# A small transfer inside an attention stage: issued by ScalarE instead of SyncE

### What does this kernel compute?

```python
# relative attention, 16 heads
scores = jnp.einsum('bihd,bjhd->bhij', Q, K) * inv_sqrt_dk
scores = scores + jnp.einsum('bihd,ijd->bhij', Q, rel_k) * inv_sqrt_dk
attn = jax.nn.softmax(scores, axis=-1)
ctx = jnp.einsum('bhij,bjhd->bihd', attn, V) + jnp.einsum('bhij,ijd->bihd', attn, rel_v)
...
# causal attention, 16 heads
att = jnp.einsum('bhqd,bhkd->bhqk', q, k) / jnp.sqrt(jnp.float32(hd))
att = jnp.where(causal, att, -jnp.inf)
att = jax.nn.softmax(att, axis=-1)
y = jnp.einsum('bhqk,bhkd->bhqd', att, v)
```

### What was edited?

The issue of the maxima moves from SyncE's stream to ScalarE's. ScalarE waits for the same semaphore and issues the same transfer, directly after its exp (and window) of the key tile that follows the one at which TensorE turns the maxima: tile 3 in most causal heads, tile 5 in relative heads and in heads 0 and 1, tile 4 in head 2. The maxima of head 0 are sent ahead of ScalarE's loop over the heads. Sizes, buffers and semaphores stay as they were.

```diff
+    def max_at(n):
+
+        return EARLY_MAX_AT[n] if n < len(EARLY) else LATE_MAX_AT if is_relative(n) else MAX_AT
...
         @block.sync
         def _(sp):
-            def maxima(n):
-
-                sp.wait_ge(a_used, turn_of["max", n, 0] + 1)
-                sp.dma_start(q[AROWS:SROWS, n % RING, :], neg_maxT[:, n % 2, :]).then_inc(max_in[n % RING], 16)
...
-            maxima(0)
             for n in range(HEADS):
...
                 if is_relative(n - 1):
                     store_window(head_of(n - 1))
-                if n + 1 < HEADS:
-                    maxima(n + 1)
...
         @block.scalar
...
+            def send_maxima(n):
+
+                act.wait_ge(a_used, turn_of["max", n, 0] + 1)
+                act.dma_start(q[AROWS:SROWS, n % RING, :], neg_maxT[:, n % 2, :]).then_inc(max_in[n % RING], 16)
...
+            send_maxima(0)
             for n in range(HEADS):
                 for j in range(NS):
...
                     if j == 0 and n >= 1:
                         keep_sums(n - 1)
+                    if j == max_at(n) + 1 and n + 1 < HEADS:
+                        send_maxima(n + 1)
```

More of the change, by code:

```diff
@@ L384, in stage_attention @@
     for n in range(HEADS):
[L385 to L389, removed]
+        counts = EARLY[n] if n < len(EARLY) else share(n + 2) if n + 2 < HEADS else [0] * NS
         for j in range(NS):
@@ L393, in stage_attention @@
                 row.append(("sums", n - 1, 0))
-            if j == max_at and n + 1 < HEADS:
+            if j == max_at(n) and n + 1 < HEADS:
                 row.append(("max", n + 1, 0))
```

### What did one profiled run look like?

The page is one execution under the profiler, slowest core; times in us unless marked ns, Lnnn a source line. Parts: engine busy times, 40 slices in busy tenths (PEclk is TensorE's granted clock), DMA queues, the critical chain, the costliest instruction groups (busy, mean ns, idle before and its releaser), DMA issues. The chain is left out here.

```text
span 639.4 us, 14711 instructions; the slowest of 8 cores (627.8 to 639.4 us)
## 1 busy us (share of the span) xinstructions
PE 589.0 (92%) x5522; PEld 365.3 (57%) x5522; DVE 492.1 (77%) x1508; ACT 432.7 (68%) x732; POOL 253.2 (40%) x259
## 2 busy tenths in 40 slices
PE   5889999899999999999999998988998999889996
PEld 2455555444555555555555554556776777468794
DVE  6368887698888887888887577658689999877663
ACT  4756555346777777777777875646978788566623
POOL 4115459820565566766650002243119634110000
PEclk9879999799999999999999999889999999989999
DMA  4212574200334434443332325651092311000000
GB/s 139 87 62 84 207 233 143 62 28 20 119 120 133 152 130 151 143 124 118 120 122 69 114 68 125 123 123 34 3 305 97 109 56 34 1 2 1 1 2 10
DMA packets 65926, 60.26 MB, mean 94 GB/s; under 512 B 19976, under 2 KB 55583, under 8 KB 65727
## 3 DMA queue, kind: packets, MB, share of 16 engines
q1 hardware_dynamic: 65855, 59.32, 30.8%
HBM read 37.40 MB, written 21.46 MB: 92 GB/s over the span
## 5 line engine op out<-in xcount | busy, mean ns | idle before, releaser
L855 ACT ACTIVATE h_probs<-h_b_ps 128x1024 f32<-128x1024 f32 (+7 forms) x256 | 210.9, 838 | 116.1 <-PE h_b_ps L1082 63.7
L902 DVE TENSOR_REDUCE h_part_max<-h_a_ps 128x1 f32<-128x512 f32 (+4 forms) x320 | 151.3, 499 | 15.6 <-PE h_a_ps L1053 15.6
L1053 PE MATMUL h_a_ps<-ks,q 96*128 96x512 bf16 (+3 forms) x544 | 145.5, 331 | 9.5 <-DVE h_part_max L902 7.3
L882 DVE TENSOR_REDUCE h_part_max<-h_a_ps 128x1 f32<-128x512 f32 (+1 forms) x192 | 101.0, 553 | 44.1 <-PE h_a_ps L1056 25.0
L1148 PE MATMUL h_o_ps<-h_probs,vs 128*32 128x256 f32 (+7 forms) x1280 | 113.2, 314 | 0.3
L1053 PEld LDWEIGHTS h_a_ps<-ks,q 96*128 96x128 bf16 x544 | 49.7, 99 | 61.5 <-DVE h_part_max L902 28.6
L1091 PE MATMUL h_b_ps<-q,ks 99*128 99x128 bf16 (+2 forms) x448 | 80.0, 289 | 0.0
L896 DVE CUSTOM_DVE_ANT_0 h_near<-h_a_ps,rel_rows 128x160 f32<-128x160 f32 (+2 forms) x160 | 48.5, 303 | 23.1 <-PE h_a_ps L1053 23.1
L1080 PE MATMUL h_b_ps<-q,ks 99*128 99x512 bf16 (+1 forms) x192 | 54.4, 342 | 8.4 <-DMA q<-h_neg_maxT 7.5
L1642 DVE TENSOR_TENSOR e_mid_pair<-e_mid,e_mid_pair 128x512 fp32r<-128x512 f32 x64 | 55.6, 913 | 6.0 <-ACT e_mid_pair L1527 5.4
L1091 PEld LDWEIGHTS h_b_ps<-q,ks 99*128 99x128 bf16 x448 | 37.1, 100 | 38.3 <-issue 25.9
(11 more groups left out here) (349 smaller groups left out, 1063.0 us busy)
## 6 DMA issues: line engine op xcount, KB each, us to landing
rel_rows<-rel SPq DMA_DIRECT2D x16, 768.0 KB, 5.4
window<-h_win SPq DMA_DIRECT2D x16, 768.0 KB, 5.7
rel<-by_distance SPq DMA_DIRECT2D x8, 520.0 KB, 5.4
e_w<-in_exp_w SPq DMA_DIRECT2D x16, 256.0 KB, 4.0
by_distance<-gates SPq DMA_DIRECT2D x8, 512.0 KB, 4.2
by_distance<-window SPq DMA_DIRECT2D x8, 504.0 KB, 5.7
by_distance<-in_mats SPq DMA_DIRECT2D x1, 2647.5 KB, 14.1
split<-h_win SPq DMA_DIRECT2D x3, 768.0 KB, 4.4
```

The costliest lines, as they stand in the source:

```text
L855: nc.scalar.activation(probs[:, j, lo:S], b_ps[j % 2][:, lo:S], ACT.Exp).then_inc(exp_done, 1)
L882: last = nc.vector.tensor_reduce(parts[:, hf:hf + 1], ps[:, 0:hi - lo], AX.X, ALU.max)
L902: last = nc.vector.tensor_reduce(parts[:, part:part + 1], ps[:, a - lo:b - lo], AX.X, ALU.max)
L1053: last = nc.tensor.matmul(ps[:, a - lo:b - lo], lhs, ks[0:AROWS, u, kind, a:b], start=(m == 0), stop=False, skip_group_check=True)
```

### How long did it take before?

| | |
|---|---|
| median of 3 runs | 650.28 us (640.23 to 681.18) |
| profiled execution, its own time | 641.12 us |
| its span on the slowest core (core 2) | 639.4 us |
| spans of the 8 cores | 627.8 to 639.4 us |
| TensorE busy, matmuls (weight loads) | 589.0 us, 92% (365.3 us) |
| VectorE busy | 492.1 us, 77% |
| ScalarE busy | 432.7 us, 68% |
| GpSimd busy | 253.2 us, 40% |
| transfers of maxima | 32, of 6 KB, all issued by SyncE |

### What happened to the run time?

Run time went up by 2.4%.

The changed kernel is slower: 657.19 us median (656.22 to 712.01) against 645.25 us of the kernel before on the same chip, and a ratio of 1.0243, 95% interval 1.0218 to 1.0267. (Some runs of both kernels fell into a disturbed state of the chip; the ratio leaves these out.) The profiled execution took 656.22 us, with spans of 644.4 to 654.5 us on the eight cores against 627.8 to 639.4.

The account below looks back on a forecast made before the run. TensorE was taken to set the pace, busy 357.7 of the heads' 375.2 us. 641.1 - 6 + 3 gave about 638 us against the profiled execution; with the higher measured median, 640 us was predicted, range 631 to 652.

Parts of the forecast that it names:

- The ceiling of the gain: TensorE's waits for the maxima at head boundaries: at most 8 us or 1.2% to gain, 6 us of it expected.
- A queue of its own: At late head boundaries ScalarE would issue about 1.6 us earlier, on its own queue; 6 us of waits gone in all.
- The small waits in the first heads stay or grow a little: First heads, where SyncE already sends at once: their small waits for the maxima stay or grow a little; no size given.
- The price on ScalarE: 0.75 us issue, 32 times: nearly free in 16 relative heads, 0.2 us in each of 15 causal heads, 3 us.
- strongest way to the other side: ScalarE's issue doesn't overlap exps, waits beside SyncE's: 15 causal heads lose 11 us; near 646, or 655 us.

### Why was the prediction wrong?

What made the kernel slower: TensorE waits longer for the negated maxima of the next head to land. Its wait for them grew from 5.8 to 16.8 us (mean of eight cores), and from the first head's copy of the maxima to the last one's the heads take 382.0 us in place of 364.5. Two causes stand behind it. The main one is large transfers of SyncE in flight ahead of the 6 KB or beside them. It is shown by runs where 10.4 us were lost (between the copies of heads 2 and 3 and of heads 7 and 8, and in the last heads), and for 1.8 us at the start; for the 4.1 us of heads 4 to 7 it is argued. The other cause is the late place of the first send in ScalarE's stream, 3.7 us.

- **The ceiling of the gain.** The prediction said that TensorE waits 8 us for these transfers on the slowest core, 6 of which would go. The total was read rightly, but not all of it stood behind a late send: one wait of 1.5 us followed a send that had left 0.3 us after the start of the copy. One large wait did go: where SyncE had been busy with loads and sent 2.0 us after the start of the copy, the stretch of that head fell from 12.28 to 9.71 us (mean of eight cores). Of the two other waits behind late sends, both in the last heads, one fell from 1.3 to 0.7 us and one grew from 0.8 to 1.3. So the gain was 2.6 us and little more, and smaller than the losses elsewhere.
- **"A queue of its own".** This step failed. The prediction counted the earlier issue and took it that the landing would follow. It did not ask what else is in flight. It read one landing of 4.8 us behind loads and put it down to the queue's order alone; at that place the landing still took 3.4 us on the queue of its own (3.7 before, mean of eight cores). With the send taken out, nothing holds SyncE back any more until the maxima are copied, and it issues 1.8 MB of stores ahead of the maxima of head 2; on the slowest core these then land in 5.8 us in place of 2.0, and TensorE waits 4.0 us. With the first head's maxima sent by SyncE again and SyncE held until each later head's were copied, so that stores and send left together, the landing was 4.4 and 3.5 us, and the kernel 1.8% slower than before. With SyncE held until they had landed, the first of these landings was 2.0 us, the two stretches between copies that this alone touched, of heads 1 to 2 and 2 to 3, were as short as before (9.12 and 8.13 us against 9.00 and 8.14), and the kernel was 1.1% slower. With all sends on SyncE but behind its stores, it was 4.4% slower. So the old place was a good one: first in the queue, ahead of the stores that the same wait held back.
- **Turns between queues.** The Trainium skill (DMA: Bandwidth & Descriptors, Queues, rings and completion order) states that a DMA engine takes turns between the queues for which it has work, a packet at a time. The traces agree with it in part at most. With stores issued at the same moment on the other queue, the first packet of the maxima started 2.7 and 2.8 us after the issue instead of 1.4, and the last one 1.0 and 0.14 us behind the first (0.13 undisturbed). With the stores 2 us ahead the first started after 2.5 to 3.5 us and the last 0.7 to 2.0 us behind it. The spread between first and last fits the taking of turns; the late start of the first, half of the delay or more, is more than one packet of the stores takes (0.2 us). With the stores ahead, the small transfer on its own queue landed in 5.2 us, just as late as behind the same stores on one queue (5.2, means of eight cores). What holds the first packet back stays open.
- **"The small waits in the first heads stay or grow a little".** Wrong: the largest single loss is there, 8.14 to 13.88 us between the copies of heads 2 and 3.
- **The start was left out.** The sum had no term for the first send. In ScalarE's stream it stands behind the copies of the tables, on the slowest core 3.6 us after VectorE's copy of the maxima begins, and TensorE has next to nothing else to do. With this one send given back to SyncE, the first stretch fell from 16.26 to 11.07 us. With it left on ScalarE, but SyncE's stores of tables held back, it was 14.47 us. So of the 5.5 us lost there, 3.7 are the late issue and 1.8 the stores. The trace of the kernel before had it: on its slowest core, 2, ScalarE's last table copy began at 46.35 us, and the maxima were ready at 42.9.
- **The price on ScalarE.** Predicted 3 us, as the strongest way to the other side 11. Measured: nothing. The 0.73 us of issue start under the exp before them and end in time that ScalarE would have idled. Undisturbed causal stretches are 7.91 us before and after, relative ones 14.24. The prediction's strongest way to the other side, issues that delay ScalarE's exps, gave 646 us, or 655 for which it showed no sum; 657 us lies near that, but not for its reason.
- **The clock, not in the sum.** A wait of 4.0 us lengthened its stretch by 6.2 us on the slowest core. TensorE's granted clock fell to 0.50 while it idled and stayed there for 5.3 us of its next work, which costs 2.6 us. Over all heads, the time lost to the lower clock outside these waits (time multiplied by one minus the granted clock) rose from 3.9 to 10.5 us, mean of eight cores. With the 11.0 us by which the waits grew that gives 17.6 us, against the 17.5 by which the heads grew. So more than a third of the loss is TensorE working at the lower of its two clocks, after waits that had let it fall.

Open: why the heads 4 to 7 kept 3.7 us of their loss with SyncE held until the maxima had landed (the loads that it pushed back are the likely reason), and how the 1.8 us in the last causal heads, which did go with that run, divide among the transfers around them.

### What carries over to other kernels?

A send also holds back what stands behind it in its stream. Before moving it to another engine, list what the old engine will now issue earlier, and what is then in flight when the small transfer must land: its landing, not its issue, is what the reader waits for. Here the small urgent transfer was safe as the first in the queue of the large ones (1.9 us), and beside them on a queue of its own it wasn't (3.4 to 4.4 us). And look at the first trip of a loop by itself, where the new engine may still be in its prologue.

### What did the runs show of the hardware?

From the start of its issue, the same 6 KB transfer landed in 1.9 to 2.1 us with nothing large ahead of it or beside it, on either queue. On SyncE's queue it was 1.9 us too with 1.0 or 1.8 MB of stores issued right behind it. It was 3.4 to 4.4 us with the same stores issued at the same moment on the other queue, 4.5 to 5.8 us with 1.8 MB of them issued from 2 us ahead on the other queue, and 4.5 to 6.0 us with these ahead on its own (each the range of the eight cores).

An issue on ScalarE takes 0.73 us and runs under an exp that has already started. ScalarE's first one in a program took 1.20 to 1.36 us, both when SyncE issued a store in the same moment and when SyncE was held until the maxima had landed; a later one that left together with a store of SyncE took 0.74 us.

After a wait of 4.0 us TensorE worked at a granted clock of 0.50 for 5.3 us.
